# A recurrent layer and a mixture of experts on eight cores: row buffers, load order, routing steps and one convolution tap moved

## The edit

It makes these moves together. The first eight groups of rows go through four buffers in place of two (`xb` is not in use yet). For tiles 0 to 4 of the code, the first tap of the convolution with its bias is made by ScalarE out of PSUM into one of two accumulators; VectorE keeps three taps. The transposes of the second norm and their logits stand one product later. The columns of the first two blocks are loaded ahead of the last tile's row stores. The steps of the routing on VectorE (`indices`, `one_hots`) are spread over more steps of block 1. The shared weights of the last blocks are asked for one block earlier, within the block and not behind it. One of the two evictions of gathered rows stands one step later. The loads for the tail go in two groups of five.

```diff
-L2_AT = {-1: [("T", 0)], 1: [("L", 0)], 2: [("T", 1)], 4: [("L", 1)], 5: [("T", 2)], 7: [("L", 2)],
-         8: [("T", 3)], 10: [("L", 3)]}
+L2_AT = {-1: [("T", 0)], 2: [("L", 0)], 3: [("T", 1)], 5: [("L", 1)], 6: [("T", 2)], 8: [("L", 2)],
+         9: [("T", 3)], 11: [("L", 3)]}
...
+    acc2 = [cacc, at("cacc2", [128, ST], F32, 198.25)]
...
+    def rows_of(G):
+        if G < 8:
+            j = G % 4
+            return (xa + xb)[j], (s_xa + s_xb)[j], 16 * (G // 4 + 1)
+        return xa[G % 2], s_xa[G % 2], 16 * ((G - 8) // 2 + 3)
...
         def load_x(G):
-            if G >= 2:
-                y.wait_ge(s_a, A["xn0", G - 2])
-            y.dma_start(out=xa[G % 2][:], in_=d_x[group(G), :]).then_inc(s_xa[G % 2], 16)
+            if G >= 4:
+                y.wait_ge(s_a, A["xn0", G - 2 if G >= 10 else G - 4])
+            x, arrived, _ = rows_of(G)
+            y.dma_start(out=x[:], in_=d_x[group(G), :]).then_inc(arrived, 16)
...
         def conv(st, c):
+            acc = cacc if st > 4 else acc2[c % 2]
+            if st > 4:
+                v.tensor_scalar(out=acc[:], in0=xhpre[:, c, 3:3 + ST], ...)
             for tap in range(1, 4):
...
         def in_evict(kind, st, m):
+                if st <= 4:
+                    if m >= 2:
+                        a.wait_ge(s_v, V["sxh", st, m - 2])
+                    elif st:
+                        a.wait_ge(s_v, V["sxh", st - 1, 10 + m])
+                    else:
+                        a.wait_ge(s_cf, 16)
+                    own()
+                    a.activation(out=acc2[m % 2][:], in_=pb[b][:, :], func=AF.Identity,
+                                 scale=cf[:, C_CONV + 4 * m:C_CONV + 4 * m + 1],
+                                 bias=cf[:, C_CB + m:C_CB + m + 1]).then_inc(s_a, A.at())
                 own()
                 a.activation(out=xhpre[:, m, 3:3 + ST], in_=pb[b][:, :], func=AF.Identity)
...
         step(1, 0)
         places()
+        step(1, 1)
+        step(1, 2)
         indices()
-        step(1, 1)
-        one_hots()
-        for m in range(2, 8):
-            step(1, m)
+        step(1, 3)
+        one_hots(0)
+        step(1, 4)
+        step(1, 5)
+        one_hots(1)
+        step(1, 6)
+        step(1, 7)
...
+                if k == LAST_OF[1] + 1 and m in (0, 5):
+                    for q in (range(8) if m == 0 else (8, 9)):
+                        a.wait_ge(s_pe, PE["f", k - 1, q] if q < 8 else PE["y", k - 1, q - 6])
+                        a.dma_start(out=wset[1][q][:].rearrange("p c n -> p (c n)"), in_=d_tab[q]).then_inc(
+                            s_ws[q], 16)
                 step(k, m)
...
-            if k == LAST_OF[1] + 1:
-                for q in range(NPC):
...
+            if st == 7:
+                y.wait_ge(s_v, V["free", 7, NC_H - 1])
+                load_columns(0)
+                load_columns(1)
             if st >= 4:
                 m0 = 4 * (st - 4)
                 store_rows(m0)
...
                     y.dma_start(out=sbrow[:], in_=d_sb2).then_inc(s_sb, 16)
-                    y.wait_ge(s_v, V["free", 7, NC_H - 1])
-                    load_columns(0)
-                    load_columns(1)
...
             if k == LAST_R + 1:
-                for n in range(NTS):
+                for n in range(5):
+                    tail_loads(n)
+            if k == LAST_R + 2:
+                for n in range(5, NTS):
                     tail_loads(n)
```

More of the change, by code:

```diff
@@ L582, in in_sums @@
         def in_sums(G):
-            v.wait_ge(s_xa[G % 2], landed(G, 2))
-            sums(0, G, "s0", [xa[G % 2][:, 0:512], xa[G % 2][:, 512:1024]])
+            x, arrived, value = rows_of(G)
+            v.wait_ge(arrived, value)
+            sums(0, G, "s0", [x[:, 0:512], x[:, 512:1024]])
         def in_rows(G):
@@ L597, in conv @@
             own()
-            v.tensor_scalar(out=cacc[:], in0=xhpre[:, c, 3:3 + ST], scalar1=cf[:, C_CONV + 4 * c:C_CONV + 4 * c + 1],
-                            scalar2=cf[:, C_CB + c:C_CB + c + 1], op0=OP.mult, op1=OP.add).then_inc(s_v, V.at())
+            acc = cacc if st > 4 else acc2[c % 2]
+            if st > 4:
+                v.tensor_scalar(out=acc[:], in0=xhpre[:, c, 3:3 + ST],
+                                scalar1=cf[:, C_CONV + 4 * c:C_CONV + 4 * c + 1],
+                                scalar2=cf[:, C_CB + c:C_CB + c + 1], op0=OP.mult, op1=OP.add).then_inc(
+                    s_v, V.at())
             for tap in range(1, 4):
                 own()
-                v.scalar_tensor_tensor(out=cacc[:] if tap < 3 else sxh[st % 2][:, c, :],
+                v.scalar_tensor_tensor(out=acc[:] if tap < 3 else sxh[st % 2][:, c, :],
                                        in0=xhpre[:, c, 3 - tap:3 - tap + ST],
                                        scalar=cf[:, C_CONV + 4 * c + tap:C_CONV + 4 * c + tap + 1],
-                                       in1=cacc[:], op0=OP.mult, op1=OP.add).then_inc(
+                                       in1=acc[:], op0=OP.mult, op1=OP.add).then_inc(
                     s_v, V.at("sxh", st, c) if tap == 3 else V.at())
@@ L847, in places, with one_hots @@
                                    op1=OP.add).then_inc(s_v, V.at())
-        def one_hots():
+        def one_hots(c):
             v.wait_ge(s_io, 16)
[L851 to L872, removed]
@@ new lines, in one_hots @@
+            own()
+            v.tensor_tensor(out=tmp[:], in0=mask[c][:], in1=rank[:], op=OP.mult).then_inc(s_v, V.at())
+            own()
+            v.tensor_reduce(out=mpos[c][:], in_=tmp[:], axis=AX.X, op=OP.add).then_inc(s_v, V.at())
+            own()
+            v.tensor_copy(out=pos[c][:], in_=mpos[c][:]).then_inc(s_v, V.at())
+            own()
+            if c:
+                v.wait_ge(s_g, G_["one", 0])
+            v.tensor_tensor(out=rwide[:], in0=mpos[c][:].unsqueeze(2).to_broadcast([128, NG, NS + 1]),
+                            in1=cr[:, C_B128:C_B128 + NS + 1].unsqueeze(1).to_broadcast([128, NG, NS + 1]),
+                            op=OP.is_ge).then_inc(s_v, V.at("rwide", c))
@@ new lines, in one_hots @@
+            own()
+            v.tensor_reduce(out=red[:], in_=rwide[:, :, 1:NS], axis=AX.X, op=OP.add).then_inc(s_v, V.at())
+            own()
+            v.scalar_tensor_tensor(out=mmod[c][:], in0=red[:], scalar=-128.0, in1=mpos[c][:],
+                                   op0=OP.mult, op1=OP.add).then_inc(s_v, V.at())
+            own()
+            v.tensor_tensor(out=oh[c][:], in0=io[:].unsqueeze(1).to_broadcast([128, NG, 128]),
+                            in1=mmod[c][:].unsqueeze(2).to_broadcast([128, NG, 128]),
+                            op=OP.is_equal).then_inc(s_v, V.at("oh", c))
@@ L1026, in in_norm @@
             own()
-            a.activation(out=xnr[G % 2][:], in_=xa[G % 2][:], func=AF.Identity, scale=rn[:, 0, G % 4, 0:1],
+            a.activation(out=xnr[G % 2][:], in_=rows_of(G)[0][:], func=AF.Identity, scale=rn[:, 0, G % 4, 0:1],
                          bias=rn[:, 0, G % 4, 1:2]).then_inc(s_a, A.at("xn0", G))
@@ L1031, in shift @@
         def shift(m):
-            a.wait_ge(s_xb[m % 2], landed(m, 2))
+            a.wait_ge(s_xb[m % 2], 32 + landed(m, 2))
             a.wait_ge(s_g, G_["r1", m])
@@ L1210, in weights_evict, with slots_evict @@
                              func=AF.Identity).then_inc(s_a, A.at("b4", k, i))
[L1212 to L1217, removed]
+        def slots_evict(k, i):
+            a.wait_ge(s_pe, PE["b4", k, i])
+            own()
+            a.activation(out=xT[k % 2][:, i], in_=pbt[4 + i].rearrange("p (c n) -> p c n", c=NC_D),
+                         func=AF.Identity).then_inc(s_a, A.at("b4", k, i))
         def tail_shift(n):
@@ L1242, in scalar_program @@
                     weights_evict(k)
-                if m == 5 and k + 1 < NBL and BLOCKS[k + 1][0] == "r":
-                    slots_evict(k + 1)
+                if m in (5, 6) and k + 1 < NBL and BLOCKS[k + 1][0] == "r":
+                    slots_evict(k + 1, m - 5)
                 if m in tail_at(k):
@@ L1248, in scalar_program @@
                     n += 1
-            if k == LAST_OF[1] + 1:
-                for q in range(NPC):
-                    a.wait_ge(s_pe, PE["f", k - 1, q] if q < 8 else PE["y", k - 1, q - 6])
-                    a.dma_start(out=wset[1][q][:].rearrange("p c n -> p (c n)"), in_=d_tab[q]).then_inc(
-                        s_ws[q], 16)
         for i in range(4):
@@ L1502, in load_residual @@
                 y.wait_ge(s_a, A["xn2", m - 2])
+            if m < 2:
+                y.wait_ge(s_a, A["xn0", 7])
             y.dma_start(out=xb[m % 2][:], in_=d_x[NT + m * 128:NT + (m + 1) * 128, :]).then_inc(s_xb[m % 2], 16)
```

## What the kernel has to compute

```python
h1 = layernorm(x)                                  # 4 sequences x 4096 tokens x 1024
gate, xh = split(h1 @ W_in.T)                      # 1536 each
xh = causal_depthwise_conv(xh, conv_w, conv_b)     # 4 taps
forget, inp = split(xh @ W_gates.T + b_gates)
alpha = exp(-8 * softplus(forget_base) * sigmoid(forget))
h = scan(alpha, sqrt(1 - alpha**2 + 1e-6) * sigmoid(inp) * xh)
x = x + layernorm((gelu(gate) * h) @ W_out.T)
t = layernorm(x)                                   # experts: top 2 of 8, and a shared one
routed = sum over the top 2 of score * swiglu((t @ w1 + b1) * (t @ w3 + b3)) @ w2 + b2
shared = the same with the shared weights
x = x + layernorm(routed + shared)
```

## Where the time went without the edit

| what | value |
|---|---|
| time, median of 3 runs | 2451.57 us (2440.97 to 2452.2) |
| profiled execution: its time, its span | 2432.76 us, 2429.7 us |
| spans of the eight cores | 2383.2 to 2429.7 us |
| TensorE busy | 2065.6 us (85%) |
| VectorE busy | 1355.9 us (56%) |
| ScalarE busy | 1145.5 us (47%) |
| GpSimd busy | 569.3 us (23%) |

### Its profile

The page is one execution under the profiler, slowest core; times in us unless marked ns, Lnnn a source line. Parts: engine busy times, 40 slices in busy tenths (PEclk is TensorE's granted clock), DMA queues, the critical chain, the costliest instruction groups (busy, mean ns, idle before and its releaser), DMA issues.

```text
span 2429.7 us, 43806 instructions; the slowest of 8 cores (2383.2 to 2429.7 us)
## 1 busy us (share of the span) xinstructions
PE 2065.6 (85%) x13730; PEld 1318.6 (54%) x13730; DVE 1355.9 (56%) x2755; ACT 1145.5 (47%) x1837; POOL 569.3 (23%) x731
## 2 busy tenths in 40 slices
PE   4398999889789788884788899999999999998693
PEld 2144444334344343332556677878778777876472
DVE  4478887727738658354675344444444354444464
ACT  2187887847357375481223243444434344343242
POOL 2200010020210301101064233333333333300434
PEclk9699999989899899896989999999999999999897
DMA  6641443471251421507089728613999877977966
GB/s 119 119 94 36 70 78 69 71 148 35 96 139 44 148 61 41 151 1 256 36 156 175 131 45 149 111 47 70 189 182 208 160 147 132 187 152 254 270 172 151
DMA packets 98467, 297.50 MB, mean 122 GB/s; under 512 B 31545, under 2 KB 31801, under 8 KB 83650
## 3 DMA queue, kind: packets, MB, share of 16 engines
q0 software_dynamic: 56128, 177.97, 42.0%
q1 hardware_dynamic: 39234, 95.77, 11.7%
q10 hardware_dynamic: 2880, 20.97, 2.6%
HBM read 661.72 MB, written 70.25 MB: 301 GB/s over the span
## 4 chain that ended last, share of the span: by engine, by line
PE 50%; DVE 18%; DMA 12%; ACT 9%; issue 8%; POOL 2%; SPq 1%; DVEq 1%; ACTq 0%; POOLq 0%
PE pb L542 26%; PE pb L382 9%; PE pb L364 6%; PE pb L512 6%; DMA yd<-ys 6%; DVE cacc L602 3%; DVE sB L619 3%; DMA xa<-xin 2%; DMA xT<-xn2td 2%; DVE sI L615 2%; DVE sI L617 1%; DVE sxh L602 1%; PE pb L398 1%; ACT sF L1089 1%; DVE bst L578 1%
## 5 line engine op out<-in xcount | busy, mean ns | idle before, releaser
L542 PE MATMUL pb<-xT,ws 128*128 128x256 bf16 x7936 | 915.7, 276 | 101.6 <-DMA xT<-xn2td 45.5
L542 PEld LDWEIGHTS pb<-xT,ws 128*128 128x128 bf16 x7936 | 778.1, 99 | 234.0 <-issue 117.8
L382 PE MATMUL pb<-sxh,wg 128*128 128x512 bf16 x2304 | 533.7, 390 | 73.3 <-DVE mv L580 40.5
L382 PEld LDWEIGHTS pb<-sxh,wg 128*128 128x128 bf16 x2304 | 230.0, 100 | 361.1 <-issue 107.8
L1372 POOL DMA_INDIRECT ws<-w,widx x230 | 230.9, 1004 | 613.7 <-PE pb L542 379.0
L939 DVE SCALAR_TENSOR_TENSOR fG<-pb,bcol,fT 128x256 f32<-128x256 f32 x368 | 161.1, 479 | 355.2 <-PE pb L542 172.4
L1177 ACT ACTIVATE fS<-fG 128x256 f32<-128x256 f32 x248 | 103.4, 417 | 505.5 <-DVE fG L943 459.8
L512 PE MATMUL pb<-ws,af 128*128 128x512 bf16 x992 | 237.4, 383 | 6.8 <-DVE af L954 6.3
L364 PE MATMUL pb<-xnt,ring 128*128 128x512 bf16 x832 | 204.6, 396 | 33.6 <-ACT geg L1060 18.8
L1172 ACT ACTIVATE fT<-pb,bcol 128x256 f32<-128x256 f32 x368 | 154.5, 471 | 58.6 <-PE pb L542 45.0
L950 DVE TENSOR_TENSOR fG<-fG,fS 128x256 f32<-128x256 f32 x248 | 109.0, 439 | 115.5 <-ACT fS L1177 104.5
(11 more groups left out here) (154 smaller groups left out, 2012.9 us busy)
## 6 DMA issues: line engine op xcount, KB each, us to landing
yd<-ys SPq DMA_DIRECT2D x92, 256.0 KB
ring<-tin POOLq DMA_DIRECT2D x84, 256.0 KB, 2.9
ws<-tab ACTq DMA_DIRECT2D x20, 1024.0 KB, 18.5
xa<-xin SPq DMA_DIRECT2D x32, 512.0 KB, 7.3
tab<-w POOLq DMA_DIRECT2D x10, 1024.0 KB, 9.6
wg<-wgates POOLq DMA_DIRECT2D x24, 384.0 KB, 15.6
xb<-xin SPq DMA_DIRECT2D x16, 512.0 KB, 4.7
x1d<-xb SPq DMA_DIRECT2D x16, 512.0 KB, 3.5
```

Of the source, the lines that this page charges most:

```text
L382: mm = t.matmul(pb[b][:, :], wg[:, 2 * mi + s, k, :], sxh[st % 2][:, k, :], start=(k == 0), stop=(k == NC_H - 1))
L542: mm = t.matmul(pb[2 * (m % 2) + q // 2][:, (q % 2) * 256:(q % 2) * 256 + 256], wset[s][m][:, 8 * q + c, :], xT[k % 2][:, :, c, :], start= ...
```

## Measured

The edit saved 0.78% of the run time.

The changed kernel takes 2432.09 us (median of 17 runs, 2418.51 to 2571.17) beside 2453.68 us for the kernel before (17 runs). The ratio is 0.9922, with a 95% interval of 0.9898 to 0.9945: 0.8% faster, some 19 us of the 57 that were forecast, and outside the range of 2368 to 2424 us.

The account below looks back on a forecast made before the run. TensorE was taken to bound most of the kernel, the change acting where it waits; 25 + 14 + 22 + 4 - 8 = 57 us less gave 2395 us, with a range of 2368 to 2424 us.

Parts of the forecast that it names:

- charged at 8 us: ScalarE, tiles 0 to 3: busy rising to about 90% with the taps, evictions coming late, 8 us lost in all.
- the way to a slower kernel: Tiles 0 to 3: ScalarE, waiting for VectorE's taps, becomes the limit; loads' gains lost; about 2475 us; slower given 0.03.
- the sigmoid's 0.69 us: ScalarE's convolution tap: taken to cost as much as its sigmoid, 0.69 us each, 8.3 us per tile.
- 25 were forecast: Start: four row buffers, the first tap off VectorE and a later row load costing nothing, 25 us together.
- gates would begin about 15 us sooner: Start: groups 0 to 3 landing about 8 us sooner, plus 6.6 us of taps off VectorE.
- the other 10 us: Start: a further group's 9.33 us load between the first and second gate products would cost nothing; part of 25 us.
- The columns of block 0: Way to block 0: columns there before, so the first block starts while the last rows are made, 14 us gained.
- The last blocks: Near the end: waits of 21.3 us for columns and 8.6 us for shared weights go; 22 of 30 us counted.
- The routing and the later norm: Spread routing and later second norm: about 4 us gained, since VectorE's work there stays the same.
- the 65 us forecast without ScalarE's charge: Whole kernel: the gains of 25, 14, 22 and 4 us, before 8 us is taken off for ScalarE's late evictions.

## Afterwards

### Why the prediction was wrong on the size

The direction, faster, was right; the gain was a third of the 57 us forecast. The main cause is the first convolution tap on ScalarE. It makes tiles 0 to 3 some 20 us longer, and that gives back more than the 13.5 us gained at the start.

- **ScalarE's tap was charged at 8 us and costs about 20 to 22.** In the mean over the cores tiles 0 to 3, taken to a mark 3.2 us into tile 4 in every kernel, lasted 411.4 us before and 431.1 us after the change. With the tap kept on ScalarE for tile 0 only, and all other moves in, they lasted 409.0 us, and the cores ended 23.3 us sooner than in the changed kernel. With the tap alone added to the kernel before they lasted 432.8 us, and the kernel took 1.0054 of its time (1.0002 to 1.0106). The forecast saw ScalarE 81% busy and took the rest as room for most of the tap. But its operations there stand in a chain of sigmoids, exponentials, table loads and evictions that VectorE and TensorE wait for: the tile grew from 91 to 97 us on core 5 while ScalarE's busy time grew from 75.1 to 84.0 us, and VectorE's wait for the decay chain in tiles 1 to 3 rose from 18.4 to 57.7 us. ScalarE had been idle for 15.9 us of that tile, yet 8.9 us more work made it 6 us longer, and 13.0 us of idle time remained in it. TensorE's waits in tiles 1 to 3 rose from 23.8 to 36.3 us. The Trainium skill, "Perfetto Trace Analysis", section "Identifying the Most-Contended Engine", takes occupancy as a fair measure of how close ScalarE is to the roofline, but not for TensorE's pipelined matmuls. The trace agrees on the matmuls: TensorE's modelled busy time rose from 86.13 to 88.97 us over the same 416 matmuls. For ScalarE the trace shows less room than the share suggests: 75.1 of 91 us left far less than 16. The wait for VectorE's taps two chunks back, which the forecast had named as the way to a slower kernel, is only 1.7 us over tiles 1 to 3; and its terms, 41 us on the path and the loads' gains lost, come to about 2490 us and not to the 2475 us that it gave.
- **The price of one tap was low, too.** It was taken as the sigmoid's 0.69 us and measured 778 ns; the sigmoid has a bias from a column, the plain eviction (599 ns) neither that nor a scale, and the tap has both. The Trainium skill, "ScalarE: Activation LUTs", section "What ACT_TABLE_LOAD costs", says that an activation with immediate scale and bias takes 186 ns + 0.833 ns per element, and that each per-partition operand adds about 93 ns. The trace agrees closely: 599, 688 and 778 ns are two steps of 89 and 90 ns, and for the plain eviction of 512 elements that rule gives an estimate of 613 ns, where 599 ns was measured.
- **The start gained 13.5 us, where 25 were forecast.** That gates would begin about 15 us sooner nearly held: 96.6 to 83.1 us, 8.0 us of it from the four buffers and the rest from the tap of tile 0. Of the other 10 us, for the row load "between the first and the second gate products", 2.4 us came, and only where the tap was taken out of tiles 1 to 4: tile 0 then lasted 98.4 us for 100.8 before. That load stood on the chain of waits, but TensorE waited only about 7 us in the whole of tile 0 (5.1 and 2.0 us for transposes and what feeds them, slowest core of before). What the start waits for now is the gate weights' load: 26.3 us, issued behind the sums in GpSimd's order.
- **The columns of block 0 gave 7.8 us for 14.** The wait of 20.9 us for them on core 5 was replaced by one of 18.6 us for the last rows of the first part, whose store and load in front took 12.62 and 8.89 us on the chain of the changed kernel.
- **The last blocks gave 20.5 us for 22, nearly the forecast.** Blocks 26 to 28 lost 26.8 us, with the waits for columns and shared weights gone, and 6.3 us came back up to the end.
- **The routing and the later norm, counted as 4 us of gain, brought a loss of 7.** Block 1, in whose steps the routing was spread, became 14.0 us shorter, but blocks 0, 2 and 3 longer by 14.7 us together. The later norm made tiles 4 to 7 6.2 us longer; put back, 4.1 us of it went, though the time (0.9918 of before) did not show it. The wait on the logits' input had only moved to the eviction of the gate's product.
- **A step left out of the sum: the split eviction of gathered rows.** TensorE then waits 11 to 20 us per core, on those looked at, for the second half at the beginning of blocks. Blocks 4 to 25 became 9.1 us longer, and with both evictions put back together they took 808.2 us for 818.3.

Summed over the cores' means: -13.5 + 19.7 + 6.2 - 7.8 + 0.7 + 9.1 - 26.8 + 6.3 = -6.1 us between the two profiled executions, the one of before being a quick one. With the tap of tiles 1 to 4, the norm and the eviction undone together the cores ended 38.0 us sooner than in the changed kernel, and 44.3 us sooner than before, and the kernel took 0.9842 of the time before: some two thirds of the 65 us forecast without ScalarE's charge were there, and these three parts, the tap first with 23.3 us, took most of it away. Why the blocks after block 1 take back what it gained was not tried.

### What to carry to other kernels

Before work is moved to another engine, add it to that engine's busy time in the one stage and set the sum, with the gaps between dependent instructions, beside the stage's length; here an engine with a chain of dependent steps, four fifths busy, had far less room than it seemed. The same tap pays in tile 0, where VectorE paces the start, and costs in the next four. A piece on the chain of waits is worth what the bottleneck engine waits for it, and a wait taken away is worth only the distance to the next one.

### What the runs showed that was not expected

Taking 6.6 us per tile from VectorE, 12 first taps of 0.55 us, did help TensorE: its wait for the last tap fell from 16.4 to 9.6 us over tiles 1 to 3 of core 5. The same taps on ScalarE cost more than that, so the tiles grew. Ahead of the first gate product it is the other way round: there the tap of tile 0 on ScalarE starts the gates 6.7 us sooner. And the ratio is a coarse witness of a single stage: with the two evictions of gathered rows together it was 0.9909 (0.9881 to 0.9936) for 0.9922 (0.9898 to 0.9945), no difference by these intervals, while the expert blocks of the traces with the split eviction and of those without it stand at least 7.7 us apart.
